# One tile of every seventh chunk of a graph layer's edges fetched row by row by SyncE and ScalarE instead of a GpSimd gather

## The edit

In every seventh chunk (28 of 196) the last of the eight tiles is no longer gathered by GpSimd. Its 128 source rows are fetched by 128 DMAs of one row (1 KB) each, 64 issued by SyncE and 64 by ScalarE, whose row numbers are loaded from SBUF into registers, 16 at a time. SyncE spreads its 64 over seven chunks and ScalarE over fourteen half chunks, behind the sigmoid. They land in `direct`, two buffers; VectorE adds that tile in an instruction of its own, after the other three of the half. The loops of SyncE, ScalarE and VectorE are written out, with constants in the place of computed indices (TensorE's stays a loop). On VectorE the row one-hot of the next chunk moves from the odd half to the even one, the column one-hot to the odd one, the counts to the end of the odd half, the window's base is loaded earlier, and in the odd half the gate comes before the multiplication. ScalarE also waits once for the source table to be stored.

```diff
-ROUNDS = CHUNKS // RING
+SPAN = 7
+DIRECTS = CHUNKS // SPAN
+ENGINE_ROWS = P // 2
...
+def direct_chunk(j):
+
+    return SPAN * j + SPAN - 1
+
+
 def gathered_tiles(c, h):
 
     first = REPEATED // P if c == CHUNKS - 1 else 0
-    return [t for t in range(h * HALF, (h + 1) * HALF) if t >= first]
-
...
+    end = TILES - 1 if c % SPAN == SPAN - 1 else TILES
+    return [t for t in range(h * HALF, (h + 1) * HALF) if first <= t < end]
+
+
+def rows_gathered(c, h):
+
+    return 16 * sum(len(gathered_tiles(k, h)) for k in range(c % RING, c + 1, RING))
+
+
+def direct_share(step, steps):
+
+    return range(ENGINE_ROWS * step // steps, ENGINE_ROWS * (step + 1) // steps)
...
+        def fetch_rows(eng, kind, row0, step, steps, nodes):
+
+
+            j, step = step // steps, step % steps
+            if j == DIRECTS:
+                return
+            if step == 0 and j >= 2:
+                eng.wait_ge(z_sum, 2 * direct_chunk(j - 2) + 2)
+            for r in direct_share(step, steps):
+                r += row0
+                if r % 16 == 0:
+                    _, nodes[:] = nc.values_load_multi_w_load_instructions(
+                        direct_idx[4 * j + r // 32:4 * j + r // 32 + 1, r % 32:r % 32 + 16], engines=(kind,), min_val=0,
+                        max_val=N - 1, skip_runtime_bounds_check_because="indices of rows of x")
+                eng.dma_start(direct[j % 2][r:r + 1, :], src_table[ds(nodes[r % 16], 1), :]) \
+                    .then_inc(direct_in[j % 4], 16)
+
         with nc.Block() as block:
 
...
                 def windowed():
-                    def load(i, k):
-                        c = 2 * i + k
+                    def load(c):
                         sp.wait_ge(z_done, 2 * c - 2)
-                        load_edges(c, k)
-                        load_window(window_base(c), k)
+                        load_edges(c, c % 2)
+                        load_window(window_base(c), c % 2)
 
                     bases_ = [window_base(k) for k in range(2)]
                     all_stored(sp, dst_stored)
                     for k in range(2):
                         load_window(bases_[k], k)
-                    with sp.Fori(1, PAIRS) as i:
-                        for k in range(2):
-                            load(i, k)
+                    sp.wait_ge(direct_idx_in, 16)
+                    nodes = []
+                    for c in range(CHUNKS):
+                        if c >= 2:
+                            load(c)
+                        for step in range(0 if c == 0 else c + 1, c + 2):
+                            fetch_rows(sp, mybir.EngineType.SP, 0, step, SPAN, nodes)
 
                 def general():
...
                 def windowed():
...
                         act.wait_ge(tr_done, s + 1)
-                        if not first:
+                        if s >= 2:
                             act.wait_ge(w2_done, s - 1)
-                        nc.scalar.copy(act_T[b][:, :], mp[b][:, :]).then_inc(aT_done, 1)
-
...
+                    def sigmoids(s):
                         act.wait_ge(z_sum, s + 1)
-                        if not first:
+                        if s >= 2:
                             act.wait_ge(msg_done, s - 1)
                             act.wait_ge(a_done, s - 1)
-                        nc.scalar.activation(sig[b][:, :, :].rearrange("p t c -> p (t c)"), zp[b][:, :],
+                        nc.scalar.activation(sig[s % 2][:, :, :].rearrange("p t c -> p (t c)"), zp[s % 2][:, :],
                                              ACT.Sigmoid).then_inc(sig_done, 1)
 
...
-                        sigmoids(s, b, first and j < 2)
-
-                    for j in range(4):
-                        step(j, j, True)
-                        if j == 0:
+                    act.wait_ge(direct_idx_in, 16)
+                    nodes = []
+                    for s in range(2 * CHUNKS):
+                        if s > 0:
+                            transposed(s - 1)
+                        sigmoids(s)
+                        if s == 0:
                             own_rows(act, OWN_EARLY, OWN_FILL)
-                    with act.Fori(1, PAIRS) as i:
-                        for j in range(4):
-                            step(4 * i + j, j, False)
-                    transposed(4 * PAIRS - 1, 1, False)
+                        for step in range(0 if s == 0 else s + 2, s + 3):
+                            fetch_rows(act, mybir.EngineType.Activation, ENGINE_ROWS, step, 2 * SPAN, nodes)
+                    transposed(2 * CHUNKS - 1)
 
...
+                all_stored(act, src_stored)
                 all_stored(act, dst_stored)
                 branches(act, general, windowed)
                 update_act(act)
...
+                    def z_add(s):
+                        c, b = s // 2, s % 2
+                        by_row = b == 1 and c % SPAN == SPAN - 1
                         dve.wait_ge(z_done, s + 1)
-                        dve.wait_ge(gathered[j], rows)
+                        dve.wait_ge(gathered[s % (2 * RING)], rows_gathered(c, b))
                         z = zp[b][:, :].rearrange("p (t c) -> p t c", t=HALF)
-                        nc.vector.tensor_tensor(z, z, gath[j // 2][:, b * HALF:(b + 1) * HALF, :], ALU.add) \
-                            .then_inc(z_sum, 1)
-
...
-                        b = j % 2
+                        tiles = HALF - 1 if by_row else HALF
+                        last = nc.vector.tensor_tensor(z[:, 0:tiles, :], z[:, 0:tiles, :],
+                                                       gath[c % RING][:, b * HALF:b * HALF + tiles, :], ALU.add)
+                        if by_row:
+                            j = c // SPAN
+                            dve.wait_ge(direct_in[j % 4], 16 * P * (j // 4 + 1))
+                            last = nc.vector.tensor_tensor(z[:, tiles, :], z[:, tiles, :], direct[j % 2][:, :], ALU.add)
+                        last.then_inc(z_sum, 1)
+
...
-                    def steps(i, first=False, last=False):
-                        for j in range(2 * RING):
-                            s, c = 2 * RING * i + j, RING * i + j // 2
-                            k = j // 2 % 2
-                            if last and j // 2 == RING - 1:
-                                rows = 16 * (HALF * i + len(gathered_tiles(CHUNKS - 1, j % 2)))
-                            else:
-                                rows = 16 * HALF * (i + 1)
-                            z_add(s, j, rows)
-                            if j % 2 and not (last and j == 2 * RING - 1):
-                                hot_rows(c + 1, 1 - k, RING // 2 * i + (j // 2 + 1) // 2 + 1)
-                            if j % 2 == 0:
-                                hot_cols(c, k, first and j < 4)
-                                counts(c, k)
-                            if j % 2 == 0 and not (first and j == 0):
-                                gate(s - 1, (j - 1) % 2, first and j <= 2)
-                            a_mul(s, j, first and j < 2)
-                            if j % 2 and not (first and j == 1):
-                                add_window(c - 1)
-                            if j % 2:
-                                gate(s - 1, (j - 1) % 2, first and j <= 2)
-
-                    hot_rows(0, 0, 1)
-                    steps(0, first=True)
-                    with dve.Fori(1, ROUNDS - 1) as i:
-                        steps(i)
-                    steps(ROUNDS - 1, last=True)
-                    gate(2 * CHUNKS - 1, 1, False)
-                    add_window(CHUNKS - 1)
+                    hot_rows(0)
+                    hot_cols(0)
+                    counts(0)
+                    for c in range(CHUNKS):
+                        z_add(2 * c)
+                        if c + 1 < CHUNKS:
+                            hot_rows(c + 1)
+                        if c > 0:
+                            gate(2 * c - 1)
+                        a_mul(2 * c)
+                        if c > 0:
+                            base = window_base(c - 1)
+                        z_add(2 * c + 1)
+                        if c + 1 < CHUNKS:
+                            hot_cols(c + 1)
+                        if c > 0:
+                            add_window(c - 1, base)
+                        gate(2 * c)
+                        a_mul(2 * c + 1)
+                        if c + 1 < CHUNKS:
+                            counts(c + 1)
+                    base = window_base(CHUNKS - 1)
+                    gate(2 * CHUNKS - 1)
+                    add_window(CHUNKS - 1, base)
                     dve.wait_ge(sums_done, CHUNKS)
...
+        "src_direct": src[SPAN - 1::SPAN, TILES - 1, :].reshape(DIRECTS * P // 32, 32),
         "dst_rows": dst_rows,
         "dst_cols": dst.transpose(2, 0, 1).reshape(P, CHUNKS * TILES),
```

More of the change, by code:

```diff
@@ L30 @@
 DEGREES = [0, 2, 6, QUADS]
-assert CHUNKS % RING == 0 and RING % 2 == 0
+assert CHUNKS % 2 == 0 and CHUNKS % SPAN == 0
 def node_start(t):
```

(97 more changed lines are left out.)

## The program it belongs to

```python
def reference(x, src, dst, edge_attr_64, w1, b1, w2, b2, wg, bg, wu, bu):   # names shortened
    h = relu(layernorm(x))                       # 6250 x 128
    m = concat([h[src], h[dst], edge_attr_64])   # 200000 x 320, dst is sorted
    messages = silu(m @ w1 + b1) @ w2 + b2
    messages = messages * sigmoid(m @ wg + bg)
    agg = segment_sum(messages, dst, 6250)
    deg = segment_sum(ones(200000), dst, 6250)
    agg = agg / maximum(deg, 1)[:, None]
    return x + silu(concat([h, agg]) @ wu + bu)
```

## Baseline

| | |
|---|---|
| time, median of 3 runs | 2056.67 us (2056.15 to 2057.72) |
| profiled execution, its own time | 2059.41 us |
| span of the profile | 2057.6 us |
| TensorE busy | 1826.8 us (89%) |
| VectorE busy | 1523.7 us (74%) |
| GpSimd busy | 1501.5 us (73%) |
| ScalarE busy | 678.5 us (33%) |
| chain that ended last, by engine | POOL 64%, issue 21%, PE 10% |
| chain that ended last, largest line | POOL gath L675 64% |

### Its profile

How to read it: one execution, slowest core, us unless ns; L and a number is a source line. 1 busy time by engine, 2 the same in 40 slices (tenths; PEclk the granted TensorE clock), 3 DMA queues, 4 the chain that set the end, 5 groups by cost and what they waited for, 6 DMA issues and landing times.

```text
span 2057.6 us, 39712 instructions
## 1 busy us (share of the span) xinstructions
PE 1826.8 (89%) x12092; PEld 1631.5 (79%) x12291; DVE 1523.7 (74%) x2391; ACT 678.5 (33%) x846; POOL 1501.5 (73%) x1590
## 2 busy tenths in 40 slices
PE   7799998888888888888898888888888888888887
PEld 6699998777877777777887777777787777778777
DVE  6588887777777777777777777777777777777775
ACT  5233333333333333333333333333333333333333
POOL 0777777777777777777777777777777777777774
PEclk9999999999999999999999999999999999999999
DMA  8766766666666666666666666666666666666662
GB/s 267 222 170 168 172 174 164 167 164 166 163 162 162 161 166 165 165 163 162 162 162 164 165 166 164 163 163 162 163 165 166 163 166 162 162 162 163 165 167 86
DMA packets 149315, 342.69 MB, mean 167 GB/s; under 512 B 35334, under 2 KB 73796, under 8 KB 149284
## 3 DMA queue, kind: packets, MB, share of 16 engines
q0 software_dynamic: 75024, 204.97, 40.1%
q1 hardware_dynamic: 70820, 135.58, 25.6%
q10 hardware_dynamic: 3440, 1.84, 0.3%
HBM read 326.24 MB, written 16.00 MB: 166 GB/s over the span
## 4 chain that ended last, share of the span: by engine, by line
POOL 64%; issue 21%; PE 10%; DVE 2%; DMA 2%; ACT 0%; ACTq 0%; POOLq 0%; DVEq 0%
POOL gath L675 64%; PE zp L917 3%; DMA gath<-src_table,idx 2%; PE mp L926 2%; PE zp L410 2%; PE sum_p L939 1%; PE mp L906 1%; POOL gath L603 1%; DVE zp L794 0%; PE mp L459 0%; PE mp L404 0%; ACTq L174 0%; POOLq L682 0%; PE mp L432 0%; ACT gath L286 0%
## 5 line engine op out<-in xcount | busy, mean ns | idle before, releaser
L675 POOL DMA_INDIRECT gath<-src_table,idx x1563 | 1483.8, 949 | 527.2 <-issue 470.0
L794 DVE TENSOR_TENSOR zp<-zp,gath 128x1024 f32<-128x1024 f32 x392 | 483.0, 1232 | 448.5 <-DMA gath<-src_table,idx 403.2
L917 PE MATMUL zp<-rhs,lhs 128*128 128x256 f32 x3136 | 762.2, 386 | 47.8 <-DVE lhs L768 42.0
L917 PEld LDWEIGHTS zp<-rhs,lhs 128*128 128x128 f32 x3136 | 568.1, 191 | 137.4 <-DVE lhs L768 70.5
L720 ACT COPY aT<-mp 128x512 f32<-128x512 f32 x392 | 229.7, 586 | 919.0 <-PE mp L906 902.8
L727 ACT ACTIVATE sig<-zp 128x1024 f32<-128x1024 f32 x392 | 401.7, 1025 | 387.1 <-DVE zp L794 385.2
L926 PE MATMUL mp<-w_square,aT 128*128 128x128 f32 x3136 | 415.7, 276 | 11.3 <-ACT aT L720 0.9
L926 PEld LDWEIGHTS mp<-w_square,aT 128*128 128x128 f32 x3136 | 416.1, 193 | 10.2
L939 PE MATMUL sum_p<-hot,msgs 128*128 128x64 f32 x3136 | 393.4, 268 | 0.0
L939 PEld LDWEIGHTS sum_p<-hot,msgs 128*128 128x128 f32 x3136 | 381.0, 192 | 0.2 <-DVE msgs L813 0.2
L906 PE MATMUL mp<-ident,acts 128*128 128x128 f32 x1568 | 244.7, 279 | 141.5 <-DVE acts L803 140.5
(11 more groups left out here) (91 smaller groups left out, 325.6 us busy)
## 6 DMA issues: line engine op xcount, KB each, us to landing
lhs<-in_dst_rows SPq DMA_DIRECT2D x196, 256.0 KB, 4.8
lhs<-in_e_ch SPq DMA_DIRECT2D x196, 256.0 KB
gath<-src_table,idx POOLq DMA_INDIRECT x1563
rhs<-dst_table SPq DMA_DIRECT2D x196, 64.0 KB
src_table<-gath SPq DMA_DIRECT2D x12, 512.0 KB, 3.5
dst_table<-sig SPq DMA_DIRECT2D x6, 512.0 KB, 4.4
out<-gath SPq DMA_DIRECT2D x12, 256.0 KB, 2.3
xs<-in_x SPq DMA_DIRECT2D x6, 256.0 KB, 6.8
```

The costliest lines, as they stand in the source:

```text
L675: return pool.indirect_dma_start(out=to, out_offset=None, in_=table[:, :], in_offset=bass.IndirectOffsetOnAxis(ap=index, axis=0))
L794: nc.vector.tensor_tensor(z, z, gath[j // 2][:, b * HALF:(b + 1) * HALF, :], ALU.add) \
L917: last = nc.tensor.matmul(zp[b][:, t * 2 * D:(t + 1) * 2 * D], lhs[k][:, e0:e0 + P], rhs[k][:, :], start=(t % 2 == 0), stop=True, skip_gro ...
```

## Measured

The edit saved 1.4% of the run time.

The changed kernel takes 2029.51 us (median of 4 runs, 2028.13 to 2029.74) against 2056.85 us for the kernel before; the ratio is 0.9864, 95% interval 0.9852 to 0.9877. 1.4% faster, 27 us. The profiled executions, 2059.41 and 2029.59 us, lie 29.8 us apart, as do their spans: the profiled execution of the kernel before was 2.6 us above its median.

A forecast was written before the change was run, and what follows sets the result against it. The prediction took GpSimd's gathers, 1.25 us each, to bound the kernel up to the update at the end. 2056.7 us less 35 for 28 gathers gives 2021.7; with about 8 lost to ScalarE's fetches, 2030 us, range 2014 to 2130.

The forecast's parts named there:

- 28 fewer of them are worth 35 us: GpSimd's gather stream: taking out 28 gathers at 1.25 us each saves 35 us if nothing else becomes the pace.
- VectorE's new order: VectorE's earlier row one-hot and other reordering: shortens waits that GpSimd covers, counted as nothing.
- The 8.8 us that the prediction read: Consumers' own pace per chunk, near 8.8 us, read while the first, early gathered chunks are used up.
- The price of a row fetch: ScalarE's 64 row fetches per seven chunks: 30 us at 0.47 us each or 44 at 0.69.
- The index loads: Four index loads on ScalarE per seven chunks: an estimated 0.8 us each, 3.4 us more.
- the 56 to 70 that were forecast: ScalarE's total us per seven chunks, work plus fetches and index loads, against GpSimd's 68.8.
- the rival in which it is, at about 2170 us: Fetches cost ScalarE 0.75 us or more; it becomes the pace at 74 us per seven chunks; slower overall: chance 0.37.
- The 8 us that were to be lost: ScalarE's fetches make some copies late, which hold up TensorE: about 8 us lost of the 35.

## Review

### Why the prediction was right

The prediction was 2030 us, and 2029.5 was measured.

- **What set the time.** It was said that GpSimd's gathers set the pace at 1.25 us each, and that 28 fewer of them are worth 35 us. This is the main cause, and it is shown: the changed kernel is 27 us faster (ratio 0.9864), and with the 28 gathers put back, the row fetches left out and the rest of the change kept, the ratio is 1.0007 (0.9998 to 1.0016). In the trace of the changed kernel the stream of gathers is 33.0 us shorter, 1928.1 us against 1961.2, and a chunk in the middle takes 9.83 us, which is what 55 gathers in seven chunks need.
- **VectorE's new order.** It was counted as nothing, because it shortens waits that GpSimd covers. With VectorE's old order and the row fetches kept the ratio was 0.9865, the same. The order is not idle: with a full ring a chunk takes 8.5 us with it and 8.8 without. But both are faster than the gathers' 9.83 us, so the difference ends as waiting time. The 8.8 us that the prediction read from the stretch of the kernel before in which the ring is full was the right figure.
- **The price of a row fetch.** It was put between 0.47 and 0.69 us on ScalarE, from issues that move 64 rows. It is smaller: busy 0.23 us, one every 0.39 us. The index loads are dearer, 1.26 us instead of 0.8. Added up as in the forecast, ScalarE needs 22.7 + 64 x 0.39 + 4 x 1.26 = 53 us in the 69 us of seven chunks, less than the 56 to 70 that were forecast. Even that is too much, because the terms overlap: in the middle of the run the issues start 0.13 us after the sigmoid does and run beside it for 0.9 us. ScalarE was never near being the pace, and the rival in which it is, at about 2170 us, needed fetches of 0.75 us, twice as dear.
- **The 8 us that were to be lost.** The amount came true, by the medians 35 - 27 = 8 us, but that is in part luck, for the reason given is only partly right. It was that copies come late because of ScalarE's fetches and hold up TensorE. Late copies did come: 42 of 392 begin more than 0.14 us after TensorE's transposes, where in the kernel before none does. But only the first cost time. On the first half chunk ScalarE issues thirteen fetches between its first sigmoid and its first copy: the copy starts 4.1 us after TensorE's transposes, TensorE stands for 4.78 us, the ring stays full and GpSimd waits 4.78 us where 0.30 is usual. That is 4.5 us on the path. With these thirteen moved ahead of the sigmoid the gap in the stream is gone and the kernel took 2023.2 us (ratio 0.9850). The 41 other late copies, 11 us together, end as time that the gathers cover: with no fetches on ScalarE at all the kernel took 2022.15 us (ratio 0.9844), a difference within the noise, and in the traces of these two kernels the stream from the 101st gather on (1792.8 and 1792.7 us) and the time from the last gather to the end (45.7 us in both) are the same.
- **The rest of the loss.** From the start of the last gather to the end the changed kernel takes 47.4 us, 3.1 more than before. Here 1.25 us are a gather that the forecast priced at its pitch and that was worth nothing: the 28th tile taken out is the last of the last chunk, and in the kernel before the addition that reads it waited for TensorE, not for the gather. So 27 gathers counted, 27 x 1.25 = 34 us. The other 1.8 us are consumers that are further behind when the stream ends. Why is open: in the two kernels without the burst in front of the first copy these 1.8 us are 0.2, and it was not tried apart. Nor was a kernel run in which SyncE's fetches alone are left out. Together the stall and the longer end are 7.6 us, near the 8 lost by the medians. The profiled executions lie closer to the forecast gain, 29.8 us apart: in the one of the kernel before, 2.6 us above its median, the gathers follow each other 1.4 ns more slowly, 2.2 us over the stream.

### What to carry to other kernels

When one engine's stream of issues sets the pace, moving a share of its items to idle queues is worth the items' pitch, as long as the other engines' own pace, read from a stretch in which the buffers are full, lies below (here 8.5 us a chunk against 9.83). An item at the very end of the stream can be worth nothing, as here the last one. Price the moved issues by their own size, and look at where the first of them stand: here thirteen fetches in front of the pipeline's first copy delayed the whole stream by 4.5 us, and the same thirteen some 7 us earlier, where ScalarE waits, left no gap in it.

### What was not expected

Issuing a DMA of one row cost ScalarE and SyncE less than issuing one of 64 rows: one row of 1 KB kept ScalarE's queue busy for 0.232 us in the median of 1792 and SyncE's for 0.225, while 64 rows of 1 KB took SyncE 0.498 in the same run. Loading 16 indices from SBUF into registers took ScalarE 1.26 us, as much as three fetches. The Trainium skill, "DMA: Bandwidth & Descriptors", section "Latency and other measured facts", gives a floor of about 600 ns for a `tensor_load`; the loads of 16 numbers here are all above it, 1.03 us at the least on ScalarE and 0.98 on SyncE.

TensorE's granted clock was lower in the mean after the change, and this cost nothing that shows. The timeline of TensorE in the changed kernel (PE alone, the idle time before the instruction in brackets):

```profile
1008.43 1.12 PE L945 MATMUL mp<-ident,acts 128*128 128x128 f32 x4 [2.30 <-DVE acts L846]
...
1016.09 0.60 PE L945 MATMUL mp<-ident,acts 128*128 128x128 f32 x4
```

After standing still for 2.30 us TensorE does four transposes in 1.12 us, at the lower level of 1.2 GHz (granted clock 0.51 from 1008.40 to 1009.60), and some 8 us later in the usual 0.60 us at 2.4 GHz (1.00 from 1016.00 to 1016.70). Over the middle of the run the granted clock was 1.00 in the kernel before and 0.97 after. With the 28 gathers put back, no row fetched by the other two and the rest of the change kept, the mean over the whole run was 0.964, against 0.991 in the kernel before, and the time was the same (ratio 1.0007): there GpSimd's stream covered it.
